# A second-layer projection merged and moved within a block of a fused attention and Mamba-2 kernel

### What is the reference?

```python
# layer 0: attention over the 4096 positions of each image
energy = jnp.einsum('bnd,bdm->bnm', q, k)
attn = jax.nn.softmax(energy, axis=-1)
x = gamma * jnp.einsum('bcn,bmn->bcm', v, attn) + x
# layer 1: Mamba-2 over the 4096 tokens of each image, 4 heads
zxbcdt = jnp.einsum('bld,ed->ble', u, in_w)      # u: normalised tokens, 256 wide
z   = zxbcdt[..., :256]
xBC = zxbcdt[..., 256:768]                       # causal conv of 4 taps, then silu
dt  = jax.nn.softplus(zxbcdt[..., -4:] + dt_bias)
# scan with decay exp(dt * A) over tokens, y: [token, 256]
y = (y + Dp * xs) * jax.nn.silu(z)
y = y * jax.lax.rsqrt(jnp.mean(y * y, axis=-1) + EPS) * rms_w
# then an output projection, a channel gate per image, and x + out * gate
```

### What does the change do?

The four columns of the weights that give dt stood in a fill of their own, with 8 float32 products of 4 columns at step 10. They now stand behind the 256 columns of z, so that each product for z has 260 columns. z is made in four fills of 128 tokens, at steps 10, 11, 13 and 15, where it was made in two fills of 256 tokens at steps 22 and 24; its buffer in SBUF is doubled, and a block has four z fills where it had two and one of dt. The arithmetic behind dt follows at step 15, the decay rows at 25 and 27 (before: 21 and 23). The third convolution group starts at step 20 instead of 21, and the first transposed group at 26 instead of 25. In step 22 VectorE does the root-mean-square guess of stage B after stage A's work. In `max_parts` a second arithmetic instruction takes the place of a copy that waited for the first, and in `attended` the reciprocal is written into spare columns of the accumulator in PSUM.

The diff, cut to its core:

```diff
@@ -47,11 +47,11 @@
 
 
 
-K_X1T, K_UT, K_DT, K_DAT, K_CUM, K_YT, K_OUT = 3, 9, 10, 21, 23, 30, 0
+K_X1T, K_UT, K_DT, K_DAT, K_CUM, K_YT, K_OUT = 3, 9, 15, 25, 27, 30, 0
 K_U = (6, 7)
-K_XBC = (11, 16, 21, 26)
-K_Z = (22, 24)
-K_XSB = (25, 27, 28, 29)
+K_XBC = (11, 16, 20, 26)
+K_Z = (10, 11, 13, 15)
+K_XSB = (26, 27, 28, 29)
 K_SRC = (1, 5, 9, 13)
 K_CB = (2, 6, 10, 14)
 K_Y = (4, 8, 12, 17)
...
-        if K == K_DT:
-            out += [("dt", A, 0)]
         if K == K_DAT:
             out += [("dAT", A, 0)]
         if K == K_CUM:
             out += [("cumT", A, 0)]
-        for r in range(2):
-            if K == K_Z[r]:
-                out += [("z", A, r)]
+        for t in range(QT):
+            if K == K_Z[t]:
+                out += [("z", A, t)]
...
-        inT_sb = sb("inT_sb", [P, CH, 2 * C + 2 * NST + NH])
+        inT_sb = sb("inT_sb", [P, CH, CONVD])
+        inz_sb = sb("inz_sb", [P, CH, C + NH])
...
-        zt = work[:, 5120:6144].rearrange("p (t c) -> p t c", t=QT)
+        zt0 = work[:, 5120:6144].rearrange("p (t c) -> p t c", t=QT)
         dAb = work[:, 6144:8192]
 
+        zt = [zt0, sb("zt1", [P, QT, C])]
...
+                   (inz_sb[:, :, 0:C], inT[:, 0:C].rearrange("(h p) n -> p h n", p=P)),
+                   (inz_sb[:, :, C:C + NH], inT[:, C + CONVD:C + CONVD + NH].rearrange("(h p) n -> p h n", p=P)),
...
-                e.wait_ge(zs_done, 2 * g + 2)
+                e.wait_ge(zs_done, QT * g + c + 1)
                 wait(e, filled, n_filled(("yT", g - 1, 1)) if g else 0)
-                e.tensor_tensor(y[:, c, :], yt[:, c % 2, 0, :], zt[:, c, :], ALU.mult).then_inc(y_ready, 1)
+                e.tensor_tensor(y[:, c, :], yt[:, c % 2, 0, :], zt[g % 2][:, c, :], ALU.mult).then_inc(y_ready, 1)
...
-                    if K == K_RMS + 1:
+                    if K == K_RMS + 2:
                         root_mean(g)
...
-                        wait(e, filled, n_filled(("z", g - 1, 1)) if g else 0)
+                        wait(e, filled, n_filled(("z", g - 1, QT - 1)) if g else 0)
...
-                if K == K_DAT - 2:
+                if K == K_DAT - 1:
                     e.wait_ge(dt_ready, g + 1)
...
+                for t in range(QT):
+                    if K == K_Z[t]:
+                        key = ("z", g, t)
                         e.wait_ge(filled, n_filled(key))
-                        wait(e, y_ready, g * QT)
-                        e.activation(zt[:, 2 * r:2 * r + 2, :], bank(key)[:, :].rearrange("p (t c) -> p t c", t=2),
-                                     ACT.Tanh, scale=0.5).then_inc(ztanh_done, 1)
+                        wait(e, y_ready, (g - 1) * QT)
+                        e.activation(zt[g % 2][:, t, :], bank(key)[:, 0:C], ACT.Tanh, scale=0.5).then_inc(ztanh_done, 1)
...
-                elif name == "dt":
+                elif name == "z":
                     e.wait_ge(uT_done, 2 * g + 2)
                     o = begin(key)
-                    for t in range(QT):
-                        for h in range(CH):
-                            mm = e.matmul(o[:, t * NH:(t + 1) * NH], uT[:, h, t * P:(t + 1) * P],
-                                          inT_sb[:, h, C + CONVD:C + CONVD + NH], start=(h == 0), stop=(h == CH - 1))
-                    mm.then_inc(filled, 1)
-                elif name == "z":
-                    o = begin(key)
-                    for t in range(2):
-                        for h in range(CH):
-                            mm = e.matmul(o[:, t * C:(t + 1) * C], uT[:, h, (2 * i + t) * P:(2 * i + t + 1) * P],
-                                          inT_sb[:, h, 0:C], start=(h == 0), stop=(h == CH - 1))
+                    for h in range(CH):
+                        mm = e.matmul(o[:, 0:C + NH], uT[:, h, i * P:(i + 1) * P], inz_sb[:, h, :],
+                                      start=(h == 0), stop=(h == CH - 1))
                     mm.then_inc(filled, 1)
...
                 v.tensor_scalar(mcol[:, 1, :], mcol[:, 0, :], -PSHIFT, 1.0 / MROW, ALU.add, ALU.mult)
-                e.drain()
                 wait(e, filled, n_filled(("mr", h - 2, 0)) if h >= 2 else 0)
-                v.tensor_copy(mparts[:, r, :, 0], mcol[:, 1, :])
+                v.tensor_scalar(mparts[:, r, :, 0], mcol[:, 0, :], -PSHIFT, 1.0 / MROW, ALU.add, ALU.mult)
                 e.drain()
                 v.tensor_tensor(mparts[:, r, :, 1], mcol[:, 1, :], mparts[:, r, :, 0], ALU.subtract)\
                     .then_inc(m_ready, 1)
...
-                v.reciprocal(rden[:, 0, :], acc[:, :, C:C + 1].rearrange("p t a -> p (t a)"))
+                v.reciprocal(acc[:, :, C + 1:C + 2], acc[:, :, C:C + 1])
...
                 e.drain()
-                v.tensor_scalar(rden[:, 1, :], rden[:, 0, :], scs[:, h // HB % 2, 7:8], None, ALU.mult)
+                v.tensor_scalar(rden[:, :], acc[:, :, C + 1:C + 2].rearrange("p t a -> p (t a)"), scs[:, h // HB % 2, 7:8],
+                                None, ALU.mult)
                 e.drain()
                 for t in range(2):
-                    v.scalar_tensor_tensor(x1[:, 2 * r + t, :], acc[:, t, 0:C], rden[:, 1, t:t + 1], xT[:, r, t, :],
+                    v.scalar_tensor_tensor(x1[:, 2 * r + t, :], acc[:, t, 0:C], rden[:, t:t + 1], xT[:, r, t, :],
                                            ALU.mult, ALU.add).then_inc(x1_done, 1)
...
-                for r in range(2):
-                    if K == K_Z[r]:
-                        key = ("z", g, r)
-                        e.wait_ge(ztanh_done, 2 * g + r + 1)
-                        v.scalar_tensor_tensor(zt[:, 2 * r:2 * r + 2, :], zt[:, 2 * r:2 * r + 2, :], 1.0,
-                                               bank(key)[:, :].rearrange("p (t c) -> p t c", t=2), ALU.add, ALU.mult)\
-                            .then_inc(zs_done, 1)
+                for t in range(QT):
+                    if K == K_Z[t]:
+                        key = ("z", g, t)
+                        e.wait_ge(ztanh_done, QT * g + t + 1)
+                        if t == 0:
+                            wait(e, dt_ready, g)
+                        v.tensor_tensor(dtt[:, 0, t * NH:(t + 1) * NH], bank(key)[:, C:C + NH], dtb[:, :], ALU.add)
+                        v.scalar_tensor_tensor(zt[g % 2][:, t, :], zt[g % 2][:, t, :], 1.0, bank(key)[:, 0:C],
+                                               ALU.add, ALU.mult).then_inc(zs_done, 1)
+                if K == K_DT:
+                    e.drain()
+                    v.scalar_tensor_tensor(dtt[:, 1, :], dtt[:, 0, :], -1.0, dtt[:, 0, :], ALU.mult, ALU.max)\
+                        .then_inc(dtabs_ready, 1)
+                    v.tensor_scalar(dtt[:, 3, :], dtt[:, 0, :], 0.0, None, ALU.max)
+                if K == K_DT + 2:
+                    e.wait_ge(dtexp_done, g + 1)
+                    v.tensor_scalar(dtt[:, 4, :], dtt[:, 2, :], 2.0, None, ALU.add)
+                    e.drain()
+                    v.reciprocal(dtt[:, 5, :], dtt[:, 4, :])
+                    e.drain()
+                    v.tensor_tensor(dtt[:, 4, :], dtt[:, 2, :], dtt[:, 5, :], ALU.mult).then_inc(dtz_ready, 1)
...
-                if K == K_RMS:
-                    e.wait_ge(sq_done, (g + 1) * QT)
-                    wait(e, yn_done, 2 * g)
-                    rsqrt_guess(rw, rwi, ms[:, :], 0.25 / C, 1e-5).then_inc(rms_guess, 1)
+
+            def mean_square(g):
+                e.wait_ge(sq_done, (g + 1) * QT)
+                wait(e, yn_done, 2 * g)
+                rsqrt_guess(rw, rwi, ms[:, :], 0.25 / C, 1e-5).then_inc(rms_guess, 1)
...
+                if K == K_RMS and 0 <= s - 2 < G:
+                    mean_square(s - 2)
```

More of the change, by code:

```diff
@@ L283, in conv_attention_mamba_kernel @@
         mix_o = sb("mix_o", [P, CH, BLK])
-        rden = sb("rden", [P, 2, 2])
+        rden = sb("rden", [P, 2])
         bst = sb("bst", [P, QT, 6])
@@ L397, in conv_attention_mamba_kernel @@
         uT_done = sem("uT_done")
-        dtin_done = sem("dtin_done")
         dtabs_ready = sem("dtabs_ready")
@@ L459, in conv_attention_mamba_kernel @@
         w_later = [(cols[:, :, :], columns),
-                   (inT_sb[:, :, :], inT.rearrange("(h p) n -> p h n", p=P)),
+                   (inT_sb[:, :, :], inT[:, C:C + CONVD].rearrange("(h p) n -> p h n", p=P)),
+                   (inz_sb[:, :, 0:C], inT[:, 0:C].rearrange("(h p) n -> p h n", p=P)),
+                   (inz_sb[:, :, C:C + NH], inT[:, C + CONVD:C + CONVD + NH].rearrange("(h p) n -> p h n", p=P)),
                    (outT_sb[:, :, :], outT.rearrange("(h p) n -> p h n", p=P)),
@@ L480, in emptied @@
                 "out": (og_done, 2 * g + i + 1), "x1T": (x1c_done, 2 * g + i + 1),
-                "uT": (uT_done, 2 * g + i + 1), "dt": (dtin_done, g + 1), "dAT": (dAr_done, g + 1),
-                "cumT": (cum16_done, g + 1), "z": (zs_done, 2 * g + i + 1), "xsB": (xsB_done, QT * g + i + 1),
+                "uT": (uT_done, 2 * g + i + 1), "dAT": (dAr_done, g + 1),
```

(3 more changed lines are left out.)

### Where does the old version spend its time?

One profiled execution on the slowest core, in us unless ns is written; L12 is line 12 of the kernel. 1 busy time (PEld: TensorE's weight loads), 2 busy tenths in 40 slices (PEclk: granted clock), 3 DMA queues, 4 the chain that ended last, 5 costly groups with the idle time before them and its releaser, 6 DMA issues. The chain is left out here.

```text
span 3132.1 us, 63156 instructions
## 1 busy us (share of the span) xinstructions
PE 2969.5 (95%) x21208; PEld 2322.8 (74%) x21208; DVE 2038.2 (65%) x3417; ACT 1922.7 (61%) x3742; POOL 2006.3 (64%) x3087
## 2 busy tenths in 40 slices
PE   6899999999999999999999999999999999999984
PEld 3767777777777777777777777777778777777763
DVE  5556666666766676676676666676666667676654
ACT  2555666666656666666665666666666666666652
POOL 2446666667756666666776656666676767777763
PEclk9999999999999999999999999999999999999996
DMA  4111111121321121222220122211221011111121
GB/s 123 49 44 33 45 58 54 35 61 40 100 71 65 58 84 48 89 77 70 83 95 30 57 85 65 78 66 64 73 90 36 30 63 62 56 63 50 55 95 67
DMA packets 101970, 200.99 MB, mean 64 GB/s; under 512 B 18480, under 2 KB 41392, under 8 KB 97264
## 3 DMA queue, kind: packets, MB, share of 16 engines
q1 hardware_dynamic: 98192, 195.08, 18.6%
q10 hardware_dynamic: 3456, 1.86, 0.2%
HBM read 131.21 MB, written 64.75 MB: 63 GB/s over the span
## 5 line engine op out<-in xcount | busy, mean ns | idle before, releaser
L723 POOL TENSOR_TENSOR p_lo<-p,p_hi 128x512 f16<-128x512 f32 x1024 | 1219.6, 1198 | 836.8 <-ACT p_hi L886 709.1
L879 ACT ACTIVATE p<-p_et 128x512 f32<-128x512 f32 x1024 | 612.2, 598 | 638.4 <-PE p_et L1138 591.7
L1156 PE MATMUL acc<-v_hi,p_hi 128*128 128x257 f16 x4096 | 955.3, 274 | 4.0 <-DVE work L1464 3.8
L1158 PE MATMUL acc<-v_lo,p_hi 128*128 128x256 f16 x4096 | 952.9, 273 | 0.0
L1420 DVE TENSOR_REDUCE maxes<-p_mx 128x1 f32<-128x1024 f32 x508 | 620.2, 1221 | 500.0 <-PE p_mx L1117 499.8
L886 ACT ACTIVATE p_hi<-p 128x512 f16<-128x512 f32 x1024 | 644.4, 629 | 10.0
L1164 PE MATMUL acc<-v_hi,p_lo 128*128 128x257 f16 x4096 | 623.0, 274 | 16.7 <-POOL p_lo L723 16.7
L1156 PEld LDWEIGHTS acc<-v_hi,p_hi 128*128 128x128 f16 x4096 | 399.8, 98 | 125.0 <-issue 54.6
L1158 PEld LDWEIGHTS acc<-v_lo,p_hi 128*128 128x128 f16 x4096 | 400.9, 98 | 118.6 <-issue 50.4
L1164 PEld LDWEIGHTS acc<-v_hi,p_lo 128*128 128x128 f16 x4096 | 400.0, 98 | 69.9 <-POOL p_lo L723 17.6
L1138 PE MATMUL p_et<-qs,kst 98*128 98x256 f16 x2048 | 393.2, 273 | 12.4 <-ACT p L879 11.7
(11 more groups left out here) (213 smaller groups left out, 4163.5 us busy)
## 6 DMA issues: line engine op xcount, KB each, us to landing
work<-rows_d SPq DMA_DIRECT2D x32, 1024.0 KB, 5.1
xin<-in_x_dram SPq DMA_DIRECT2D x48, 512.0 KB, 5.2
xr<-in_x_dram SPq DMA_DIRECT2D x32, 512.0 KB, 3.7
x_d<-x1c SPq DMA_DIRECT2D x31, 512.0 KB, 3.0
og_d<-og SPq DMA_DIRECT2D x29, 512.0 KB, 2.7
mix_x<-x_d SPq DMA_DIRECT2D x25, 512.0 KB, 4.7
mix_o<-og_d SPq DMA_DIRECT2D x24, 512.0 KB, 5.6
out_dram<-mix_o SPq DMA_DIRECT2D x24, 512.0 KB, 2.8
```

What stands on the lines that cost most here:

```text
L723: e.tensor_tensor(p_lo[:, n % RING, :], p32[:, n % P32S, :], p_hi[:, n % RING, :], ALU.subtract).then_inc(lo_pool, 1)
L879: e.activation(p32[:, n % P32S, :], p_et[:, :], ACT.Exp).then_inc(exp_done, 1)
L1156: e.matmul(acc[:, t, 0:C + 1], p_hi[:, r, at:at + P], v_hi[:, 2 * k + kk, 0:C + 1], start=(k == 0 and kk == 0), stop=False)
L1158: e.matmul(acc[:, t, 0:C], p_hi[:, r, at:at + P], v_lo[:, 2 * k + kk, :], start=False, stop=False, skip_group_check=True)
```

### How long did it take before?

| | before |
|---|---|
| time, median of 3 runs | 3138.85 us (3138.73 to 3141.56) |
| the profiled execution: its time, its span | 3134.2 us, 3132.1 us |
| PE (TensorE matmul) busy | 2969.5 us, 95% |
| PEld (weight load) busy | 2322.8 us, 74% |
| DVE (VectorE) busy | 2038.2 us, 65% |
| ACT (ScalarE) busy | 1922.7 us, 61% |
| POOL (GpSimd) busy | 2006.3 us, 64% |

### Did it help?

New time over old: 0.9937, so faster.

| | before | after |
|---|---|---|
| time, median | 3138.79 us (3136.62 to 3141.56, 4 runs) | 3118.99 us (3117.45 to 3119.77, 4 runs) |
| ratio, 95% interval | | 0.9937 (0.9925 to 0.9949) |
| span of the profiled execution | 3132.1 us | 3117.6 us |

The change made the kernel 0.6% faster, 19.8 us, where 60 us were forecast; the time lies outside the range. (The profiled execution of the kernel before was 4.6 us quicker than its median, so the spans differ by 14.5 us only.)

A forecast was written before the change was run, and what follows sets the result against it. The prediction took PE to bound the kernel nearly everywhere. From 3138.85 us it took 57 for PE work and 6 for the tail, added 3 for new waits, and reached 3079 us, range 3060 to 3102.

The forecast's parts named there:

- PE's work: -57 us: On PE, dt's fill of 59.1 us goes and z's wider records add 1.9 us: net -57 us.
- PE work that goes away should shorten the run almost in full: Whole run: PE, busy 972.44 of 1000 us, sets the time, so removed work counts unless a new wait replaces it.
- New waits for the banks of the z fills: +3 us: z fills hold banks until ScalarE and VectorE have read them: 0.1 us a block, 3 us in 32.
- The way to a slower kernel that was named: PE waits 1.9 us in two of four z fills per block: +122 us, 3198 us; slower by over 0.2%: chance 0.04.
- The shorter chains and the convolution group a step earlier: 0: Chains in `max_parts` and `attended`, and the earlier convolution group, are nearly always off PE's path: 0 us.
- The tail: -6 us: In the tail, z fills moved between the convolution groups mostly leave the chain of waits: -6 us.
- the 9.8 us of z on the chain of waits: In the tail, two z fills with their PE, ScalarE and VectorE parts stand on the chain: about 9.8 us together.

### Why the prediction missed

The direction was right, and a third of the size came (19.8 us for 60 us). The main cause of the measured outcome is this: merging dt into z took 1.73 us of PE work from every block, as forecast, but moving the z fills away from steps 22 and 24 left PE waiting for VectorE. At step 24 PE needs the maxima's rows (a small fill that turns the row maxima of the energies into two more rows of the queries), and VectorE makes their pieces in step 22 behind a maximum and a convolution tap. Before, the pieces lay ready 2.0 us ahead of PE; now PE waits for them, and at step 20 for the silu ahead of the third convolution group. Of the 3.55 us of z's work that left steps 20 to 27 only 2.43 us came back as time, 35 us lost over the run. In the tail, behind the last attention step, z and dt came late and the run got 14.2 us longer there.

- *PE's work: -57 us.* Right. From start to start dt held PE for 1.70 us a block and z for 3.55 us; after the change z with dt's columns holds it for 4 x 0.88 = 3.52 us, so 1.73 us went, 54 us in 31 blocks. dt's 16 matmul records of 4 columns stood 106 ns apart, start to start. By the Trainium skill, "TensorE: Matmul & The Clock Gate", section "LDWEIGHTS (loading the stationary operand)", a weight load takes about its number of columns divided by 1.2 in ns, which gives an estimate of 107 ns for 128 columns; this trace agrees by the spacing of the records (a weight-load record by itself spans 192 ns and overlaps its neighbours).
- *"PE work that goes away should shorten the run almost in full."* This step failed. It took the 97% of busy time in the middle of the run as PE's limit in every step. Two float32 transposes more in step 24, 13 us of PE work in all, left the time at 3120.2 us for 3119.0: the length of that step is set by VectorE. With three small parts of the change put back as before (a copy among the pieces of the rows, the place where attention's reciprocal is written, step 22's root-mean-square guess ahead of the tap), the kernel took 3154.2 us, 35 us more. The same three parts put alone into the kernel before, where z's fills cover VectorE, brought nothing: it took 3145.2 us for 3137.9, and its step 24 kept its length. The busy share stayed at 972.3 of 1000 us through the change and did not show it. The Trainium skill, "Perfetto Trace Analysis", section "Identifying the Most-Contended Engine", says that TensorE's matmul busy share is not a good measure of how close a kernel is to the roofline. That is in line with this case, where 13 us more of matmuls fitted in for 1.2 us.
- *What the step overlooked on GpSimd.* In a usual block of the changed kernel the last piece of the rows took 0.96 us where it took 0.16 us before, and it ended 0.02 us behind a product on GpSimd that ran beside it. GpSimd does these products in a row there, behind dt's softplus, which moved from steps 13 to 16 to steps 18 to 21. The 0.8 us is more than PE's wait in such a block (step 24 took 2.70 us, and 2.28 us where PE did not wait). So most of the wait at step 24 may come from there; no run moved the softplus or the products by themselves, and the share stays open.
- *New waits for the banks of the z fills: +3 us.* Steps 8 to 15 grew by 1.79 us a block for 1.82 us of added work, so the balance was near nothing, but not for the reason given: step 14 grew by 0.30 us a block, 9 us in all, with waits for z's bank in it, and step 15 gave about as much back, since z's fills now cover three long waits for ScalarE. The way to a slower kernel that was named, PE waiting for 1.9 us in two z fills of each block, did not come. The larger waits came where work had left: 0.62 us a block at step 24 for the maxima's rows, 0.60 us at steps 20 and 21 for the silu ahead of the third convolution group, 0.31 us in steps 25 to 27, less 0.41 us by which step 23 got shorter.
- *The shorter chains and the convolution group a step earlier: 0.* Wrong. The three small parts are worth 35 us once z has moved. With the third convolution group alone put back to step 21 the kernel saved the wait at step 20 (0.54 us a block) and made the rows later by more: 3152.6 us. Neither half of the change helps by itself: the small parts alone made the kernel 7 us slower than before, the moves of z, dt and the group alone 15 us slower (3154.2 for 3139.0 us), and together they made it 20 us faster.
- *The tail: -6 us.* Wrong in sign: from the last energies to the end 122.9 us became 137.1 us. I read the 9.8 us of z on the chain of waits as a saving. The chain shows only what ended last: the root mean square of the block before ended on GpSimd 2.3 us ahead of the second z fill, so little could be won. And in the last block dt's arithmetic, moved from step 10 to 15, came behind the convolution taps on VectorE; GpSimd stood 14.0 us for it with that same root mean square behind it in its queue, and the transposes of y started 9.6 us later. With z and dt of the last block alone put ahead of the taps, the kernel took 3107.5 us, 11.5 us less, and the tail 126.7 us; that is 10.4 of the 14.2 us.

What stays open: how the 0.31 us behind step 24 divides among the engines, and whether the wait at step 24 can go without a new one. With the rows' fill a step later in both halves steps 24 to 26 took 0.30 us less and steps 8 to 10 1.33 us more (3154.6 us). In the block looked at the rows' own maxima were complete 8.1 us before their last piece was, so doing the pieces ahead of the later half's maximum in VectorE's queue, or dt's softplus elsewhere on GpSimd, are the next things to try; neither was run.

### What carries over to other kernels?

An engine that is 97% busy over a stretch need not set the pace in every step of it. Before taking work from it, look in each step at how long the other engines' results lie ready before it asks for them: that slack, here 2.0 us, bounds what taking work away is worth there. Then ask whether the other engine is late because its data is late or only because of the order of its queue. Where work moves, look first for waits at the place that it leaves. In a tail, a piece on the chain of waits is worth only the time by which it ends behind the next chain, and a short piece in an in-order queue must not be put behind long ones that others don't wait for.

### What did the runs show of the hardware?

The output fill in the tail, the same eight matmul records, took 3.70 us at a granted clock of 1.00, 5.28 us at 0.69 and 6.24 us at 0.59. Ahead of the last PE had been idle for 11.2 us waiting for dA, and the clock was still 0.50, which is the lower of its two levels, in the 9.2 us of light work between. How soon the clock comes back is not told by the z fills alone: with the small parts alone in the kernel before, the z fills stood ahead as they had, the granted clock was 0.88 in the 8.4 us before the output fill, and the fill still took 6.07 us, at 0.60.

The last piece of the maxima's rows, an operation of VectorE on 128x2 elements, took 0.17 us in one block of the kernel before and 0.96 us in the same block after; its mean rose from 437 to 641 ns. Of its 64 executions 31 took over 0.4 us before and 49 after. Every one of these long ones ended 16 to 25 ns behind the end of a GpSimd operation that ran beside it; of the short ones 9 of 33 and 1 of 15 ended within 0.12 us of such an end. In the block shown it was a GpSimd product of 1.15 us. So a tiny operation of VectorE lasted as long as the GpSimd operation beside it still ran. What the two share no run shows, and short ones beside a running GpSimd operation occur too.
